# Query and key parts sent straight from their tiles into the stacks, with projections shared out anew

### What is the reference?

```python
x = x + einsum('bij,bjk->bik', T[steps - 1], x)                     # L0
x = x + einsum('bnh,boh->bno', x, W1[subject]) + b1[subject]        # L1
# L2: seq1 = x, seq2 = a second input, 512 rows each
query = seq2 + b_self
key   = concat([seq1 + b_prev, seq2 + b_self]);  value = concat([seq1, seq2])
q, k, v = (query @ Wq + bq), (key @ Wk + bk), (value @ Wv + bv)     # split into 16 heads
score_prev = q @ k[:512].T * SCALE, masked beyond seq_len1
score_self = (q * k[512:]).sum(-1) * SCALE                          # each row's own key
weights = softmax([score_prev, score_self])
attn = weights[:-1] @ v[:512] + weights[-1] * v[512:]
x = x + attn @ Wo + bo
x = x + einsum('bti,bio->bto', x, W3[cat]) + b3[cat]                # L3
```

### What does the change do?

The parts go from their tiles into the stack by one transfer for each part and place: six of 256 KB for a group, with no DRAM tensor between. What used to wait for the stores before it overwrote a part now waits until the stack of the group before has landed. The rows of mask and picks are issued after the query parts and ahead of the key parts. The last group's query parts are issued ahead of two loads for the next sample. VectorE makes `k_lo` of group 1 ahead of `spread_rows` in group 0. In all samples but the last, `shares` puts one chunk less between the tiles of group 1, and in group 2 one less between the tiles, one less behind them and three more ahead of the last weighing (`close` 4 in place of 1).

```diff
--- before.py
+++ after.py
@@ -106,7 +106,6 @@
         len_f = mx[0:B, 0, 0:1]
         masks = nc.dram_tensor("masks", (B + 1, D), F32, kind="Internal").ap()
         picks = nc.dram_tensor("picks", (HG, HG * D), F32, kind="Internal").ap()
-        qk_rows = nc.dram_tensor("qk_rows", (2, 2, 3, P, D), F32, kind="Internal").ap()
         wo_parts = nc.dram_tensor("wo_parts", (2, P, C, D), F32, kind="Internal").ap()
 
 
@@ -141,7 +140,7 @@
         q_ready, qhi_ready, q_split = sem("q_ready"), sem("qhi_ready"), sem("q_split")
         prod_ready, vself_ready, v_ready = sem("prod_ready"), sem("vself_ready"), sem("v_ready")
         khi_ready, k_split = sem("khi_ready"), sem("k_split")
-        picks_kept, q_kept, k_kept = sem("picks_kept"), sem("q_kept"), sem("k_kept")
+        picks_kept = sem("picks_kept")
         qst_in = [sem(f"qst_in{s}") for s in range(2)]
         kst_in = [sem(f"kst_in{s}") for s in range(2)]
         m_ready, red_ready, negm_ready = sem("m_ready"), sem("red_ready"), sem("negm_ready")
@@ -210,10 +209,18 @@
             return (kst, qst)[h][:, 1, m]
 
         def q_filled(i, g):
-            return 16 * (3 * i + g // 2 + 2)
+            return 16 * (7 * i + 1 + 3 * (g // 2 + 1))
 
         def k_filled(i, g):
-            return 16 * (4 * i + g // 2 + 3)
+            return 16 * (8 * i + 2 + 3 * (g // 2 + 1))
+
+
+        def wait_stacked(eng, filled, count, i, g):
+
+            if g:
+                eng.wait_ge(filled[(g - 1) % 2], count(i, g - 1))
+            elif not at_start(i):
+                eng.wait_ge(filled[(G - 1) % 2], count(i - 1, G - 1))
 
         def cols(m):
             return slice(P * m, P * m + P)
@@ -263,55 +270,46 @@
                         sp.wait_ge(w1_lo, kc + 1)
                     sp.dma_start(src_seq(i, kc), flat(seqT[bass.ds(i, 1), kc])).then_inc(seq_in[kc], 16)
 
-            def keep(which, s, src, places, ready, count, kept):
+            def stack(dst, s, src, places, ready, count, filled):
+
                 sp.wait_ge(ready, count)
                 for t in places:
-                    sp.dma_start(qk_rows[s, which, t], src[:, :].bitcast(F32)).then_inc(kept, 16)
+                    sp.dma_start(dst[DH * t:DH * t + DH, s].bitcast(F32), src[:, :].bitcast(F32)).then_inc(filled, 16)
 
             def fill_row(dst, row, s, source, filled):
 
                 sp.dma_start(dst[row:row + 1, s].bitcast(F32),
                              source.rearrange("a (o n) -> a o n", o=1).to_broadcast([1, HG, D])).then_inc(filled, 16)
 
-            def keep_q(i, g):
-                keep(0, g % 2, q_hi, (0, 2), qhi_ready, G * i + g + 1, q_kept)
-                keep(0, g % 2, q_lo, (1,), q_split, G * i + g + 1, q_kept)
-
-            def keep_k(i, g):
-                keep(1, g % 2, k_hi, (0, 1), khi_ready, G * i + g + 1, k_kept)
-                keep(1, g % 2, k_lo, (2,), k_split, G * i + g + 1, k_kept)
-
-            def stack(dst, which, s, kept, count, filled):
-                sp.wait_ge(kept, count)
-                sp.dma_start(dst[0:ROW_MASK, s].bitcast(F32),
-                             qk_rows[s, which].rearrange("t (d h) n -> (t d) h n", h=HG)).then_inc(filled, 16)
-
             def fill(i, g):
                 s, group = g % 2, G * i + g
-                kept, freed = 48 * (group + 1), TILES * (group - 1)
+                ready, split, freed = group + 1, group + 1, TILES * (group - 1) if g else C * (i + 1)
                 if not isinstance(i, int):
-                    kept, freed = sp.lower_val(kept), sp.lower_val(freed)
-                if g == 0:
-                    sp.wait_ge(x2_sum, C * (i + 1))
-                else:
-                    wait(sp, sp_ready, freed)
+                    ready, split, freed = sp.lower_val(ready), sp.lower_val(split), sp.lower_val(freed)
+                wait(sp, sp_ready if g else x2_sum, freed)
+                stack(qst, s, q_hi, (0, 2), qhi_ready, ready, qst_in[s])
+                stack(qst, s, q_lo, (1,), q_split, split, qst_in[s])
                 if g < 2:
                     fill_row(qst, ROW_MASK, s, masks[B:B + 1, :], qst_in[s])
                     sp.dma_start(kst[ROW_LESS:K_ALL, s].bitcast(F32),
                                  picks.rearrange("a (h n) -> a h n", h=HG)).then_inc(kst_in[s], 16)
                     fill_row(kst, ROW_MASK, s, masks[bass.ds(i, 1), :], kst_in[s])
-                if g < G - 1:
-                    keep_q(i, g)
-                stack(qst, 0, s, q_kept, kept, qst_in[s])
-                keep_k(i, g)
-                stack(kst, 1, s, k_kept, kept, kst_in[s])
+
+            def fill_k(i, g):
+                ready = split = G * i + g + 1
+                if not isinstance(i, int):
+                    ready, split = sp.lower_val(ready), sp.lower_val(split)
+                stack(kst, g % 2, k_hi, (0, 1), khi_ready, ready, kst_in[g % 2])
+                stack(kst, g % 2, k_lo, (2,), k_split, split, kst_in[g % 2])
 
             def body(i, last):
                 fill(i, 0)
+                fill_k(i, 0)
                 if at_start(i):
                     for n in range(C):
                         load(wo[n], raw_shared(3, n), w_lo, C + n + 1)
                 fill(i, 1)
+                fill_k(i, 1)
                 if at_start(i):
                     for part in range(2):
                         sp.wait_ge(w_lo, 3 * C)
@@ -323,11 +321,12 @@
                     for kc in range(2, C):
                         load_t(i + 1, kc, used, value + kc + 1)
                 fill(i, 2)
-                keep_q(i, 3)
+                fill_k(i, 2)
+                fill(i, 3)
                 if not last:
                     for kc in range(2):
                         load_t(i + 1, kc, xb_lo, C * (i + 1) + kc + 1)
-                fill(i, 3)
+                fill_k(i, 3)
                 if at_start(i):
                     sp.wait_ge(wo_kept, 32)
                 if not last:
@@ -659,8 +658,8 @@
 
                 shares = (((1, 2, 1, 2, 1, 1, 1), 4, 2, 0, 1), ((1, 2, 1, 2, 1, 1, 0), 4, 2, 1, 1),
                           ((1, 2, 1, 2, 1, 1, 0), 4, 2, 1, 1), ((1, 1, 1, 1, 0, 0, 0), 0, 0, 0, 0)) if last else (
-                          ((1, 2, 1, 2, 1, 1, 1), 5, 2, 1, 0), ((1, 2, 1, 2, 1, 2, 0), 4, 2, 1, 1),
-                          ((1, 2, 1, 2, 1, 2, 0), 5, 2, 1, 1), ((1, 2, 1, 2, 1, 1, 0), 4, 2, 1, 1))
+                          ((1, 2, 1, 2, 1, 1, 1), 5, 2, 1, 0), ((1, 2, 1, 2, 1, 1, 0), 4, 2, 1, 1),
+                          ((1, 2, 1, 1, 1, 2, 0), 4, 2, 1, 4), ((1, 2, 1, 2, 1, 1, 0), 4, 2, 1, 1))
                 for g in range(G):
                     between, tail, behind, first, close = shares[g]
                     max_tile(g, 0)
@@ -729,7 +728,7 @@
                     act.wait_ge(bias_ready, 2)
                 act.wait_ge(gemm_ready, units(i) + U_Q[g] + 1)
                 wait(act, ss_ready, G * i + g)
-                wait(act, q_kept, 48 * (G * i + g))
+                wait_stacked(act, qst_in, q_filled, i, g)
                 act.activation(q_hi[:, :], gb[U_Q[g] % 2][:, :], ACT.Identity, bias=bcol[:, BQ, g:g + 1], scale=SCALE
                                ).then_inc(qhi_ready, 1)
                 act.activation(q_f[:, :], gb[U_Q[g] % 2][:, :], ACT.Identity, bias=bcol[:, BQ, g:g + 1], scale=SCALE
@@ -739,7 +738,7 @@
                 if at_start(i) and g == 0:
                     act.wait_ge(bias_ready, 4)
                 act.wait_ge(gemm_ready, units(i) + U_K[g] + 1)
-                wait(act, k_kept, 48 * (G * i + g))
+                wait_stacked(act, kst_in, k_filled, i, g)
                 act.activation(k_hi[:, :], gb[U_K[g] % 2][:, :], ACT.Identity, bias=bcol[:, BK, g:g + 1]
                                ).then_inc(khi_ready, 1)
 
@@ -936,7 +935,7 @@
             def split_q(i, g):
                 pool.wait_ge(q_ready, G * i + g + 1)
                 pool.wait_ge(qhi_ready, G * i + g + 1)
-                pool.wait_ge(q_kept, 48 * (G * i + g))
+                wait_stacked(pool, qst_in, q_filled, i, g)
                 pool.tensor_tensor(q_lo[:, :], q_f[:, :], q_hi[:, :].bitcast(F32), ALU.subtract).then_inc(q_split, 1)
 
             def add_probs(c, other, ready):
@@ -1068,12 +1067,12 @@
 
             def split_q0(i):
                 dve.wait_ge(q_ready, G * i + 1)
-                wait(dve, q_kept, 48 * G * i)
+                wait_stacked(dve, qst_in, q_filled, i, 0)
                 dve.tensor_tensor(q_lo[:, :], q_f[:, :], q_hi[:, :].bitcast(F32), ALU.subtract).then_inc(q_split, 1)
 
             def split_k(i, g):
                 dve.wait_ge(khi_ready, G * i + g + 1)
-                wait(dve, k_kept, 48 * (G * i + g))
+                wait_stacked(dve, kst_in, k_filled, i, g)
                 dve.scalar_tensor_tensor(out=k_lo[:, :], in0=gb[U_K[g] % 2][:, :], scalar=bcol[:, BK, g:g + 1],
                                          in1=k_hi[:, :].bitcast(F32), op0=ALU.add, op1=ALU.subtract
                                          ).then_inc(k_split, 1)
```

(4 more changed lines are left out.)

### What does the profiler show before the change?

One profiled execution on the slowest core, in us unless ns is written; L12 is line 12 of the kernel. 1 busy time (PEld: TensorE's weight loads), 2 busy tenths in 40 slices (PEclk: granted clock), 3 DMA queues, 4 the chain that ended last, 5 costly groups with the idle time before them and its releaser, 6 DMA issues.

```text
span 1453.1 us, 18868 instructions
## 1 busy us (share of the span) xinstructions
PE 1376.7 (95%) x6368; PEld 921.8 (63%) x6368; DVE 790.9 (54%) x1243; ACT 583.4 (40%) x855; POOL 564.9 (39%) x240
## 2 busy tenths in 40 slices
PE   7899999999999999999999999999999999999988
PEld 5666567665676557765577555865558665586645
DVE  4366643566446664355744566535664466635653
ACT  4334442344424353244432543434344334533442
POOL 4145440454404454044540454406533165232532
PEclk9999999999999999999999999999999999999989
DMA  6454433344334443354333542344523435333340
GB/s 210 148 174 131 159 117 90 116 136 155 114 92 143 144 131 101 89 159 144 116 101 114 176 132 92 117 133 135 188 74 113 131 103 188 101 111 96 104 157 29
DMA packets 76057, 184.00 MB, mean 127 GB/s; under 512 B 11807, under 2 KB 12063, under 8 KB 67504
## 3 DMA queue, kind: packets, MB, share of 16 engines
q1 hardware_dynamic: 76024, 183.57, 40.5%
HBM read 122.67 MB, written 60.87 MB: 126 GB/s over the span
## 4 chain that ended last, share of the span: by engine, by line
PE 69%; DMA 10%; DVE 7%; ACT 6%; issue 4%; POOL 2%; SPq 1%; DVEq 0%; ACTq 0%
PE gb L407 14%; PE gb L408 13%; PE gb L409 13%; PE sc L563 8%; PE pv L618 5%; PE sc L579 5%; DMA kst<-qk_rows 5%; DMA qk_rows<-k_lo 4%; ACT probs L781 4%; DVE mx L1087 4%; PE ms L636 3%; PE pv L589 2%; PE pv L598 1%; PE sc L407 1%; DMA qk_rows<-q_lo 1%
## 5 line engine op out<-in xcount | busy, mean ns | idle before, releaser
L943 POOL TENSOR_TENSOR probs<-probs 128x2048 f32<-128x2048 f32 x80 | 366.2, 4590 | 407.8 <-PE pv L618 405.9
L1087 DVE TENSOR_REDUCE mx<-sc 128x2 f32<-128x1024 f32 x256 | 313.3, 1224 | 172.5 <-PE sc L563 169.2
L781 ACT ACTIVATE probs<-sc 128x1024 f32<-128x1024 f32 x256 | 246.8, 1025 | 65.5 <-PE sc L579 65.5
L563 PE MATMUL sc<-kst,qst 97*128 97x512 f32 x512 | 175.5, 424 | 23.1 <-DMA kst<-qk_rows 16.2
L579 PE MATMUL sc<-qst,kst 101*128 101x512 f32 x512 | 176.7, 443 | 10.2 <-ACT probs L781 7.8
L579 PEld LDWEIGHTS sc<-qst,kst 101*128 101x128 f32 x512 | 88.1, 198 | 112.9 <-ACT probs L781 95.4
L940 POOL TENSOR_TENSOR q_lo<-q_f,q_hi 128x512 fp32r<-128x512 f32 x24 | 30.9, 1288 | 329.6 <-ACT q_f L735 329.6
L563 PEld LDWEIGHTS sc<-kst,qst 97*128 97x128 f32 x512 | 91.3, 194 | 92.0 <-issue 63.3
L618 PE MATMUL pv<-probs,v_sb 128*32 128x512 f32 x1024 | 137.2, 608 | 2.7 <-ACT probs L781 2.7
L750 ACT ACTIVATE vself<-gb 128x512 f32<-128x512 f32 x32 | 19.1, 598 | 181.2 <-PE gb L409 181.2
L927 POOL TENSOR_TENSOR qst<-raw,kst 128x512 fp32r<-128x512 f32 x32 | 41.7, 1324 | 119.2 <-ACT kst L725 119.2
(11 more groups left out here) (156 smaller groups left out, 2846.4 us busy)
## 6 DMA issues: line engine op xcount, KB each, us to landing
qst<-qk_rows SPq DMA_DIRECT2D x32, 768.0 KB
kst<-qk_rows SPq DMA_DIRECT2D x32, 768.0 KB
qk_rows<-q_hi SPq DMA_DIRECT2D x64, 256.0 KB, 2.3
qk_rows<-k_hi SPq DMA_DIRECT2D x64, 256.0 KB, 5.5
ts_s<-wo_parts SPq DMA_DIRECT2D x16, 1024.0 KB, 5.9
raw<-in_w_blk SPq DMA_DIRECT2D x36, 256.0 KB, 2.7
raw<-in_Tt SPq DMA_DIRECT2D x32, 256.0 KB, 3.5
qk_rows<-q_lo SPq DMA_DIRECT2D x32, 256.0 KB, 2.0
```

What stands on the lines that cost most here:

```text
L563: mm = pe.matmul(sc[t % 2][:, j], qst[0:K_MAX, slot, h0 + j, cols(c)], kst[0:K_MAX, slot, h0 + j, :], start=True, stop=True)
L781: act.activation(probs[:, t // 2, 2 * (t % 2):2 * (t % 2) + 2], sc[t % 2][:, :, :], ACT.Exp).then_inc(probs_ready, 1)
L943: pool.tensor_tensor(probs[:, c], probs[:, c], probs[:, other], ALU.add).then_inc(ready, 1)
L1087: dve.tensor_reduce(mx[:, c, h0:h0 + 2], sc[t % 2][:, :, :], AX.X, ALU.max).then_inc(red_ready, 1)
```

### How long did it take before?

| | before |
|---|---|
| time, median of 3 runs | 1444.2 us (1442.73 to 1450.04) |
| the profiled execution's own time | 1454.92 us |
| its span | 1453.1 us |
| TensorE busy | 1376.7 us, 95% |
| VectorE busy | 790.9 us, 54% |
| ScalarE busy | 583.4 us, 40% |
| GpSimd busy | 564.9 us, 39% |
| moved by DMA | 184.00 MB, 40.5% of 16 engines' span on the main queue |
| mean granted TensorE clock | 0.976 |

### What did the forecast say?

TensorE, busy 95% of the span, was taken as the bound. Gains of 16.2 + 16.5 + 12 + 5 = 50 us, less 7 us given back, took 1444.2 us to 1401 us, between 1386 and 1420 us.

### What happened to the run time?

Faster: a run takes 3.3% less time than it did.

The kernel after takes 1399.5 us (median of four runs, 1397.75 to 1400.81) against 1446.7 us before on the same chip. The ratio is 0.9674, with a 95% interval of 0.9642 to 0.9706, so about 47 us are gained.

A forecast was written before the change was run, and what follows sets the result against it.

The forecast's parts named there:

- The stack term: TensorE's 12 waits for the stacked keys: all 16.2 us gone, plus 5 us of lower clock behind three of them.
- The low key part's term: TensorE's 7 waits in group 2 for the low key part: 16.5 us gone, plus about 12 us of lower clock.
- The give-back: 7 us returned for less slack of exponentials and maxima between tiles and VectorE's 0.76 us split ahead of needed rows.
- The early split: VectorE making the low key part earlier in a sample's second group helps the stack wait; no separate size.
- the direct way must only be ready in time: Key transfers to the stack: even a direct transfer of 8 us would land ahead of TensorE.
- The way to end slower: Three key transfers into 32 partitions take some 20 us, not 10.3 us; kernel about 1570 us; slower given 0.04.
- the two hops of the keys: Low key part's path to the stack: store to DRAM 4.73 us, read back 5.58 us, 10.3 us in all.

### Why was the prediction right, and where it was wrong?

**The main cause.** The kernel after takes 1399.5 us where the kernel before took 1446.7 us on the same chip. TensorE bounds this kernel and stood still at two places in the attention: until the stack of keys had come by way of DRAM (16.2 us, and 5.6 us more ahead of the same matmul with no releaser named), and until VectorE had made the low key part (16.5 us in 7 waits). Behind each of the seven, and behind five of the 15 waits for the stack, it ran for some us at 1.2 GHz. The change takes away both waits. With the direct transfers alone the kernel took 1414.1 us against 1451.5 us, 37.4 us less; with the new shares alone 1431.2 us, 20.3 us less; with both, and VectorE in its old order, 1397.0 us, 54.5 us less on that chip. All executions of the kernel before lie between 1442.7 and 1456.0 us, so gains taken on different chips agree to some us only.

**The time was right**, 1401 us forecast and 1399.5 us measured, but two terms of the sum were wrong and offset each other. That the sum came out so near is luck in part.

**The stack term was too small.** The forecast took 16.2 us of waits and 5 us of clock, 21 us. The waits did go, and with them three more in front of the same matmul, 5.6 us, which the forecast left out. The clock was mis-sized: it had been read behind one wait (1.7 us) and counted three times, while five waits were followed by a drop, two of 1.7 us, two of 3.4 us and one of 5.1 us, some 15 us. With the direct transfers alone busy time on TensorE fell by 18.7 us, from 1376.7 to 1358.0 us; beside the 15 us of clock, two drops of 1.7 us behind the waits for the low key part did not come in that kernel. With the 21.8 us of waits the 18.7 us are all of the difference between the two spans (1453.1 and 1412.5 us).

**The low key part's term was too large.** The forecast took 16.5 us of waits and 12 us of clock. The waits went, and the 12 us of clock came back, but with the new shares alone busy time fell by only 6.5 us (1376.7 to 1370.2 us). The new shares gave 20.3 us on the kernel before and 17.1 us on top of the direct transfers. A drop that lost 1.7 us of granted clock there lengthened the stretch by 0.6 to 1.6 us, the less the nearer it lay to the score matmuls that wait for ScalarE's exponentials. Read so, time at the lower clock counts only where TensorE would have been busy at full clock; no run changed the exponentials to show it. The Trainium skill, in "TensorE: Matmul & The Clock Gate", section "Terms", prices throttled time at its length times (1 - K/N), K/N being the share of the clock that is let through; the trace comes near it behind the stack waits, where a drop of 3.4 us made the work up to the next such wait 3.1 us longer (29.97 against 26.83 us), and not here, where 0.6 to 1.6 us stand against 1.7 us.

**The give-back was too large.** 7 us were given back for less slack between the tiles and for VectorE's split ahead of the spread rows. Only 2.0 us of waits for the spread rows came (3.2 against 1.2 us); those on the exponentials and the maxima did not grow. The early split was also said to help the wait for the stack. With direct transfers it does not: without it the kernel took 1397.0 us and had no such wait.

**That the direct way must only be ready in time** was right: a direct transfer of 8 us was judged soon enough. In group 0 the stack has landed 9.3 us after the low key part, some 7.5 us after the issue of its transfer began, with about 2 us to spare. **The way to end slower**, that transfers into 32 partitions are slow, was half true: they ran at 128 to 130 GB/s with all DMA engines busy, and the three for the keys took some 9 us. The read back of the keys before had run at 266 GB/s. It cost nothing because it ended 2 us ahead of its use; had the parts taken the 20 us that the prediction feared, TensorE would have waited.

**What the prediction did not see** is that it did not take the whole change: with the keys alone still through DRAM the kernel took 1400.4 us, with the queries alone 1402.3 us. It had put the wait down to the two hops of the keys; the keys still made both, and the waits for them fell to 2.2 us. In group 0 they landed 14 us after the low query part where it had taken 16.3 us, with nothing of the queries to be read back beside them. Both kernels have the new shares and the early split too, and what those add there was not tried. Fewer bytes were not the gain: the kernels with 159 MB are as fast as the one with 134 MB.

### What carries over to other kernels?

A short wait of the bounding engine costs its own length and, in this kernel, often a stretch at the lower clock after it; read that from busy time with and without the wait, site by site, and count it only where nothing else paces the engine. When a wait is an overshoot of 1 to 3 us, look for the cheapest piece of the chain ahead of it: here either of two was enough. On a queue that issues in order, a wait for a transfer to land belongs behind the loads that others need: two loads moved ahead of it here were worth 21 us.

### What did the runs show of the hardware that was not expected?

- Transfers from one SBUF tile into 32 partitions ran at 128 to 130 GB/s at a DMA share of 1.07 to 1.08, so 50 MB less traffic took more engine time (46.1% against 40.5%). The read back of the keys by one transfer from DRAM had run at 266 GB/s. By "SBUF — State Buffer", section "Door 1: The DMA port swizzle", in the Trainium skill, partitions 0 to 31 reach 8 of the 16 ports, and by its mapping the 96 rows of the old read back reach all; 128 against 266 GB/s fits that, but no run here changed the partitions alone.
- A VectorE subtraction took 4.88 instead of 0.69 us when it began 0.24 us after a GpSimd addition of 4.56 us. In that kernel VectorE was busy for 818.6 us instead of 791.0 us. The Trainium skill ("SBUF — State Buffer", section "SBUF: two separate sides") has whichever of the two starts first take a shared port pair for its whole instruction, when VectorE's has two inputs in SBUF and GpSimd's reads SBUF; the trace agrees, since the subtraction, which has two, ended 0.56 us after the addition.
- Equal waits did not have equal drops: after seven waits of 2.35 us for the low key part the clock fell seven times in the kernel before and five times with the direct transfers alone. Of the 15 waits for the stack (0.7 to 3.6 us) a drop followed five, also one of 1.34 us, while others of 1.34 and 1.31 us had none.
